# Two-layer relational graph block on one core: the source sort moved from the second dense stage into the first edge stage

## The chip, the cores and the metric

The kernel runs on one core of a Trainium2 chip (trn2). The metric is the device time of one execution in microseconds. The kernel before was run three times: median 4821.69 us, 4817.64 to 4833.87. All numbers in the profile come from one further execution under the profiler.

## The reference, cut to what matters

N = 100000 nodes of 128 floats, E = 50000 edges with a source, a destination and one of 8 relations. Both graph layers work on normalised rows.

```python
h = relu(layernorm(x))
for l in (0, 1):                       # relational layers, no relu behind the last
    xW   = einsum('ni,rio->rno', h, W[l])
    agg  = segment_sum(xW[etype, src], etype * N + dst)
    agg  = agg / max(count of the segment, 1)      # mean over each (relation, dst)
    h    = agg.sum over relations + h @ root[l] + bias[l]     # relu between layers
x = x + h
h = relu(layernorm(x)) @ weight        # attention layer, 4 heads of 32
alpha = leaky_relu(e_src[src] + e_dst[dst])        # softmax over edges of one src
x = x + segment_sum(softmax(alpha) * h[dst], src) + bias
```

## The kernel before, in words

**Stages.** The program is a row of blocks with a barrier between each two. (1) `edge_keys` and `dst_sort`: the edges get a key relation x 2^17 + destination, and a bitonic network sorts 65536 keys with their sources as values. (2) `dense_first`: all rows of x are normalised, turned and multiplied with `root[0]`, 98 blocks of 1024 rows, into `y_scratch`. (3) `rgcn_edges` with layer 0: adds the edge messages to `y_scratch`. (4) `dense_second`: the same for `root[1]` plus the residual, from `y_scratch` into `out`. (5) `rgcn_edges` with layer 1: messages added to `out`. (6) `gat_scores`, `gat_softmax`, `gat_edges`: the attention layer, over the edges in the order of their source.

**The sort network.** 2^16 keys lie as 128 partitions x 512. There are 136 compare stages; those between partitions are done after TensorE has turned the matrix (14 turns). In `dst_sort` VectorE (lines 566 to 568) computes per stage the comparison, the minimum and the maximum of the key halves, then two predicated copies of the values (lines 589 and 591). ScalarE (line 609) saves one half of the values ahead of them. The second sort, of the same edges by source (`network` and `src_order`), runs on VectorE alone (lines 259 to 269) and is cut into 443 pieces, so that it can be woven into another stage: `order_schedule` gives each of the 98 blocks of `dense_second` up to 6 pieces, which are two compare stages, and ends a block's share where TensorE has to turn.

**An edge stage.** 398 tiles of 128 edges (each relation padded to full tiles) stand in 100 groups of four. For each group VectorE normalises the gathered rows (layer 0 alone) and builds matrices `Sw` of equal keys (line 1292), TensorE sums the rows of equal destinations (line 1341) and multiplies with the relation's weights (line 1350), ScalarE copies each result, and GpSimd adds the messages to DRAM with one indirect DMA per tile (line 1260). The ring of messages holds four groups.

**Gates.** Two scatters that add to one row must not be in flight together. At most three are in flight. SyncE clears tiles one by one (`clear`, lines 1232 to 1242): tile t waits until t-3 has landed, and for the landing of t-1 and t-2 if t is among the first six, if the relation changes at t, or if t opens a group with the key on which the last group ended. For t from 6 on the counts to wait for are read from a list `gate_a`, which `dst_order` computes during `dense_first`.

**Rows for the edge stages.** While a dense stage runs, GpSimd gathers the source rows of 97 of the 100 groups, four indirect DMAs each (line 916). The first `KEPT` groups (30 and 38) stay in SBUF; the others go through a ring of four buffers to `spool_scratch`. SyncE's queue puts them there (`put_away`, line 932); in `dense_second` it stands in that queue behind the loads of the same block (lines 1093 and 1095), from block 38 on. In the edge stage SyncE loads them back (line 1229), in order with the clearing of tiles, four groups ahead. The last three groups are gathered at the start of the edge stage (line 1267).

Of the kernel before, what the change touches and what calls it, by code (L numbers as in the profile page):

```python
# [13 lines left out]
D = 128  # L14
# [3 lines left out]
P = 128  # L18
# [10 lines left out]
U = 4  # L29
# [10 lines left out]
NB = 98  # L40
# [3 lines left out]
KEPT = (30, 38)  # L44
# [3 lines left out]
BLOCK_PIECES = 6  # L48
# [5 lines left out]
def gnn_program(nc, x, src, dst, etype, w_rel, roots, biases, w_gat, att, b_gat, out):  # L54
# [12 lines left out]
    with ctx:  # L67
# [99 lines left out]
        key_c, gat_c, own_c, put_c = [sb(name, [P, TC]) for name in ("key_c", "gat_c", "own_c", "put_c")]  # L167
        with nc.sbuf_tensor("early_1", [P, KEPT[1] * U, D], f32) as early:
            with (phase_semaphores(nc, ctx) as phase,
                  src_order(nc, phase, chain_of, ps, ident, dump, K_c, V_c, psgn, pstep,  # L170
                            key_c, gat_c, own_c, put_c, up_c, down_c) as order):
# [254 lines left out]
def edge_keys(nc, sem, chain_of, ps, ones, src, dst, etype, psgn, pstep, dump, count_i, K, V, K_c, V_c):  # L426
# [6 lines left out]
    with ExitStack() as st:  # L433
# [18 lines left out]
        def gpsimd(pool):  # L452
# [3 lines left out]
            pool.iota(count_i[:, 0, :], pattern=[[16, CT // FLIGHT], [0, FLIGHT]], base=0, channel_multiplier=0).then_inc(s_io, 1)  # L456
# [67 lines left out]
def dst_sort(nc, sem, ps, ident, K, V, psgn, pstep, key_a, gat_i):  # L524
# [7 lines left out]
    with ExitStack() as st:  # L532
        m = st.enter_context(nc.sbuf_tensor("n_m", [P, 2, FREE // 2], i32))
        kept = st.enter_context(nc.sbuf_tensor("n_kept", [P, FREE // 2], f32))
        keyed, moved, settled, kept_ready = sem("n_keyed"), sem("n_moved"), sem("n_settled"), sem("n_kept_ready")
# [6 lines left out]
        def vector(dve):  # L542
# [13 lines left out]
            for n, (k, turned, flip, turn) in enumerate(stages):  # L556
# [1148 lines left out]
```

## Time and profile before

| what | value |
|---|---|
| median of 3 runs | 4821.69 us |
| profiled execution, its own time | 4857.96 us |
| its span | 4856.1 us |
| VectorE busy | 2808.0 us (58%) |
| GpSimd busy | 3268.8 us (67%) |
| TensorE matmul busy | 2886.1 us (59%) |
| ScalarE busy | 1606.4 us (33%) |
| DMA moved | 614.83 MB, mean 127 GB/s |

Times of stages are counted from the span's start. The page's second part cuts the span into 40 slices and gives each engine's busy share in tenths. In groups of instructions the name of an output stands left of the arrow, with ring numbers left out: `e_` marks an edge stage, `d_` a dense stage, `K_a` and `V_a` are keys and values of the destination sort, `K_c` and `V_c` those of the source sort. PE is TensorE, DVE VectorE, ACT ScalarE, POOL GpSimd, SP SyncE; a q behind a name is the engine's queue.

### The profile page before, as it was taken

To read this page: it belongs to the slowest core of one execution; us is meant where nothing else is said; L and a number is where in the kernel's file an instruction comes from. 1 tells how busy PE (TensorE), PEld (TensorE's weight loads), DVE (VectorE), ACT (ScalarE), POOL (GpSimd) and SP (SyncE) were. 2 spreads that over 40 slices of the span, in tenths; PEclk is the share of its full clock that TensorE was granted. 3 is DMA by queue.
4 is the path that set the end of the run, shared out by engine and by line. 5 is a ranking of instruction groups with operands and counts; after the bars stand their busy time and mean duration, and the time that the engine had idled before them with its cause. 6 is when DMAs were issued, how large, how long until landed. Compare 5 with 4: busy or idle time off the path is not lost. (4 is left out here: it accounts for less than half of the span.)

```text
span 4856.1 us, 65610 instructions
## 1 busy us (share of the span) xinstructions
PE 2886.1 (59%) x15279; PEld 2429.8 (50%) x15279; DVE 2808.0 (58%) x9069; ACT 1606.4 (33%) x3704; POOL 3268.8 (67%) x2785
## 2 busy tenths in 40 slices
PE   0116666665556456456666565637777777538886
PEld 0015666443444345456544344436666666537775
DVE  9988777543444379798433233324444444488886
ACT  1237888333333312112211111125555555400000
POOL 0017677677777777887577777777777777427776
PEclk9998989888888878778888778855555555569998
DMA  1017899334444478789533444423333333224443
GB/s 35 0 40 229 297 310 305 63 34 55 63 63 66 52 261 292 242 305 364 175 33 33 58 62 65 63 53 104 105 104 104 104 105 107 77 65 154 153 153 112
DMA packets 345406, 614.83 MB, mean 127 GB/s; under 512 B 63039, under 2 KB 168118, under 8 KB 344886
## 3 DMA queue, kind: packets, MB, share of 16 engines
q1 hardware_dynamic: 153174, 378.68, 23.0%
q0 software_dynamic: 177856, 181.84, 21.3%
q10 hardware_dynamic: 14112, 51.39, 2.7%
q8 instruction: 93, 1.52, 0.1%
q14 instruction: 171, 1.40, 0.1%
HBM read 344.53 MB, written 267.12 MB: 126 GB/s over the span
## 5 line engine op out<-in xcount | busy, mean ns | idle before, releaser
L1341 PE MATMUL ps<-e_Sw,e_hid 128*128 128x512 f32 (+3 forms) x1600 | 671.8, 579 | 587.6 <-ACT e_hid L1305 291.2
L1392 POOL DMA_INDIRECT s_xin<-out,s_gidx x784 | 747.8, 954 | 247.9 <-issue 228.6
L1341 PEld LDWEIGHTS ps<-e_Sw,e_hid 128*128 128x128 f32 x1600 | 380.2, 249 | 881.3 <-issue 406.8
L1260 POOL DMA_INDIRECT out<-e_msg,put_i x398 | 627.0, 1575 | 206.0 <-issue 140.8
L1260 POOL DMA_INDIRECT y_scratch<-e_msg,put_i x398 | 618.3, 1554 | 209.0 <-issue 140.0
L1599 POOL DMA_INDIRECT out<-g_msg,g_pidx x392 | 387.2, 988 | 252.5 <-DVE g_msg L1639 138.7
L1292 DVE TENSOR_SCALAR e_Sw<-ps,key_a,w_a 128x512 f32<-128x512 f32 (+3 forms) x800 | 433.0, 604 | 191.9 <-PE ps L1333 191.7
L1424 DVE TENSOR_TENSOR s_hid<-s_xin,bias_bc 128x1024 f32<-128x1024 f32 x98 | 121.1, 1235 | 506.3 <-DMA s_xin<-out,s_gidx 506.3
L916 POOL DMA_INDIRECT early<-in_x,gat_i x120 | 116.5, 971 | 376.8 <-issue 376.8
L1468 PE MATMUL ps<-ident,s_hid 128*128 128x128 f32 x784 | 192.7, 427 | 274.1 <-ACT s_hid L898 274.1
L1476 PE MATMUL ps<-wg,s_hidT 128*128 128x128 f32 x784 | 305.4, 493 | 67.3 <-ACT s_hidT L1449 67.3
L916 POOL DMA_INDIRECT d_grow<-y_scratch,gat_i x236 | 293.6, 1244 | 71.9 <-issue 67.4
L898 ACT ACTIVATE s_hid<-s_hid,s_nbias,s_rstd 128x128 f32<-128x128 f32 x784 | 312.0, 480 | 46.2 <-DVE s_nbias L883 46.2
L1667 PE MATMUL ps<-g_gs,g_S 128*128 128x128 f32 x1960 | 272.1, 300 | 80.2 <-DVE g_msg L1639 76.1
L916 POOL DMA_INDIRECT d_grow<-in_x,gat_i x268 | 252.8, 943 | 97.2 <-issue 79.6
L898 ACT ACTIVATE d_hid<-d_xin,d_nbias,d_rstd 128x128 f32<-128x128 f32 x784 | 310.9, 481 | 0.0
L1138 ACT ACTIVATE d_hidT<-ps,b_col 128x512 f32<-128x512 f32 x196 | 127.2, 685 | 539.6 <-PE ps L1160 396.2
L1667 PEld LDWEIGHTS ps<-g_gs,g_S 128*128 128x128 f32 x1960 | 254.3, 211 | 95.3 <-issue 88.7
L1468 PEld LDWEIGHTS ps<-ident,s_hid 128*128 128x128 f32 x784 | 153.7, 223 | 282.7 <-ACT s_hid L898 179.3
L1055 PE MATMUL ps<-root,d_hidT 128*128 128x128 f32 x1568 | 230.4, 308 | 100.4 <-DVE d_yo L1012 100.1
L1168 PE MATMUL ps<-root,d_hidT 128*128 128x128 f32 x1568 | 245.5, 323 | 64.3 <-DVE d_yo L1127 64.3
L1350 PE MATMUL ps<-W,e_CT 128*128 x1600 | 251.3, 307 | 41.9 <-issue 41.7
(290 smaller groups left out, 6478.5 us busy)
## 6 DMA issues: line engine op xcount, KB each, us to landing
d_xin<-in_x SPq DMA_DIRECT2D x98, 512.0 KB, 5.9
y_scratch<-d_yo SPq DMA_DIRECT2D x98, 512.0 KB, 3.9
d_xin<-y_scratch SPq DMA_DIRECT2D x98, 512.0 KB, 7.1
d_rin<-in_x SPq DMA_DIRECT2D x98, 512.0 KB, 7.1
out<-d_yo ACTq DMA_DIRECT2D x98, 512.0 KB, 5.7
spool_scratch<-d_grow SPq DMA_DIRECT2D x126, 256.0 KB, 6.0
e_back<-spool_scratch SPq DMA_DIRECT2D x126, 256.0 KB, 2.7
o_scratch<-s_xin SPq DMA_DIRECT2D x98, 256.0 KB, 2.1
```

The lines of the kernel that those rows point to most:

```text
L898: last = nc.scalar.activation(hid[s][:, r, :], x[s][:, r, :], mybir.ActivationFunctionType.Relu, bias=nbias[s][:, r:r + 1], scale=rstd[s][ ...
L916: nc.gpsimd.indirect_dma_start(to[:, u, :], None, table, bass.IndirectOffsetOnAxis(ap=gat_i[:, t:t + 1], axis=0)).then_inc(done, 16)
L1168: mm = nc.tensor.matmul(ps[4 + 2 * (s % 2) + k][:, r * D:(r + 1) * D], hidT[s % 2][:, k * 4 + r, :], root, start=True, stop=True)
L1260: nc.gpsimd.indirect_dma_start(target, bass.IndirectOffsetOnAxis(ap=put_i[:, t:t + 1], axis=0), msg[b % RING][:, t % U, :], None, compute_ ...
L1292: eq = v.tensor_scalar(Sw[s % 2][:, u, u * P:GRP], ps[s % 2][:, u * P:GRP], key_a[:, t:t + 1], w_a[:, t:t + 1], ALU.is_equal, ALU.mult)
L1341: mm = nc.tensor.matmul(ps[2 + s % 2][:, u * P:GRP], hid[s % 2][:, u, :], Sw[s % 2][:, u, u * P:GRP], start=u == 0, stop=u == U - 1)
L1350: mm = nc.tensor.matmul(ps[4 + s % 2][:, u * P:(u + 1) * P], CT[s % 2][:, u, :], W[:, layer, bass.ds(rel[u] * D, D)], start=True, stop=True)
L1392: nc.gpsimd.indirect_dma_start(xin[s][:, side * U + u, :], None, rows, bass.IndirectOffsetOnAxis(ap=gidx[s][:, side, u:u + 1], axis=0)).th ...
L1468: t = nc.tensor.transpose(ps[2 * (s % 2) + k][:, u * P:(u + 1) * P], hid[s][:, k * U + u, :], ident[:, :])
L1476: nc.tensor.matmul(ps[4 + s % 2][:, u * D:(u + 1) * D], hidT[s % 2][:, u, :], wg[:, 0:D], start=True, stop=True)
L1599: nc.gpsimd.indirect_dma_start(target, bass.IndirectOffsetOnAxis(ap=pidx[s][:, u:u + 1], axis=0), msg[s][:, u, :], None).then_inc(put[s], 16)
L1667: mm = nc.tensor.matmul(ps[2 + s % 2][:, to * D:(to + 1) * D], S[s % 2][:, u, to * P:(to + 1) * P], gs[s % 2][:, u, :], start=to == 0, sto ...
```

## The change

- **Sort reordered.** In `dst_sort` the maximum of the keys is issued behind the first predicated copy, except in stages before or behind a turn or with a sign flip. There the maximum comes ahead of it and the flip between the two copies. The first copy waits for the comparison and for ScalarE's copy, not for the keys.
- **Gates by key ranges.** At a change of relation tile t waits for t-1 or t-2 only if its highest destination is at least the lowest of that tile. The list now also serves tiles 1 to 5. `dst_order` turns the last column of each tile's keys for it. Counts start at 16, since the first three gathers of the stage signal the same semaphores as the scatters.
- **Source sort moved.** `src_order` runs beside `rgcn_edges` of layer 0, in its 100 groups, up to 6 pieces behind `Sw` of a group, with two PSUM banks of its own, and no longer beside `dense_second`.
- **Loads moved.** The spooled groups are loaded from ScalarE's queue instead of SyncE's, behind the copy of the collected rows.
- **Kept groups.** 27 and 43 instead of 30 and 38.

```diff
-KEPT = (30, 38)
+KEPT = (27, 43)
...
-BLOCK_PIECES = 6
+GROUP_PIECES = 6
...
+        key_c, gat_c, own_c, put_c = [sb(name, [P, TC]) for name in ("key_c", "gat_c", "own_c", "put_c")]
...
+            with (phase_semaphores(nc, ctx) as phase,
+                  src_order(nc, phase, chain_of, ps[6:8], ident, dump, K_c, V_c, psgn, pstep,
+                            key_c, gat_c, own_c, put_c, up_c, down_c) as order):
+                rgcn_edges(nc, phase, ps, ident, x, y_dram, W, 0, bias_bc, epsc, key_a, w_a, gat_i, put_i, rel_a, gate_a, early, spool, order)
...
-                rgcn_edges(nc, phase, ps, ident, x, y_dram, W, 0, bias_bc, epsc, key_a, w_a, gat_i, put_i, rel_a, gate_a, early, spool)
...
-                  src_order(nc, phase, chain_of, ps, ident, dump, K_c, V_c, psgn, pstep,
-                            key_c, gat_c, own_c, put_c, up_c, down_c) as order):
-                dense_second(nc, phase, ps, ident, y_dram, x, out, root[:, 1, :], bias_bc, b0_col, gat_i, early, spool, order)
+                dense_second(nc, phase, ps, ident, y_dram, x, out, root[:, 1, :], bias_bc, b0_col, gat_i, early, spool)
             with phase_semaphores(nc, ctx) as phase:
-                rgcn_edges(nc, phase, ps, ident, y_dram, out, W, 1, bias_bc, epsc, key_a, w_a, gat_i, put_i, rel_a, gate_a, early, spool)
+                rgcn_edges(nc, phase, ps, ident, y_dram, out, W, 1, bias_bc, epsc, key_a, w_a, gat_i, put_i, rel_a, gate_a, early, spool, None)
...
-            pool.iota(count_i[:, 0, :], pattern=[[16, CT // FLIGHT], [0, FLIGHT]], base=0, channel_multiplier=0).then_inc(s_io, 1)
+            pool.iota(count_i[:, 0, :], pattern=[[16, CT // FLIGHT], [0, FLIGHT]], base=16, channel_multiplier=0).then_inc(s_io, 1)
...
+                cur = 1 - cur
                 settle_keys()
-                v.tensor_tensor(swap, ka, kb, ALU.is_gt)
+                v.tensor_tensor(swap, ka, kb, ALU.is_gt).then_inc(compared, 1)
                 v.tensor_tensor(low, ka, kb, ALU.min)
-                new_keys(v.tensor_tensor(high, ka, kb, ALU.max))
-                cur = 1 - cur
+                keys_first = turned or turn or flip is not None
+                if keys_first:
+                    high_keys = v.tensor_tensor(high, ka, kb, ALU.max)
+                    if turn and flip is None:
+                        high_keys.then_inc(asked, 1)
+                    else:
+                        new_keys(high_keys)
+                dve.wait_ge(compared, n + 1)
+                dve.wait_ge(kept_ready, n + 1)
+                v.copy_predicated(va, swap, vb).then_inc(moved, 1)
+                if not keys_first:
+                    new_keys(v.tensor_tensor(high, ka, kb, ALU.max))
                 if flip is not None:
...
+                        flipped = v.tensor_scalar(kk, kk, -1.0, None, ALU.mult)
...
-                        new_keys(v.tensor_scalar(K[cur][:, :], K[cur][:, :], sign, None, ALU.mult))
-                if turn:
-                    asks += 1
-                    settle_keys()
-                    dve.sem_inc(asked, 1)
-                dve.wait_ge(kept_ready, n + 1)
-                settle_keys()
-                v.copy_predicated(va, swap, vb).then_inc(moved, 1)
+                        flipped = v.tensor_scalar(K[cur][:, :], K[cur][:, :], sign, None, ALU.mult)
+                    if turn:
+                        flipped.then_inc(asked, 1)
+                    else:
+                        new_keys(flipped)
+                asks += turn
                 dve.wait_ge(moved, n + 1)
                 v.copy_predicated(vb, swap, kept[:, :].rearrange("p (b k) -> p b k", k=k)).then_inc(settled, 1)
...
-                    of = bank_v
                     act.wait_ge(values_turned, turns)
-                    nc.scalar.activation(V[:, :], bank_v[:, :], ACT.Copy)
                 else:
                     act.wait_ge(settled, n + 1)
-                nc.scalar.activation(kept[:, :].rearrange("p (b k) -> p b k", k=k), halves(of[:, :], k)[0],
-                                     ACT.Copy).then_inc(kept_ready, 1)
+                of = bank_v if turned else V
+                copied = nc.scalar.activation(kept[:, :].rearrange("p (b k) -> p b k", k=k), halves(of[:, :], k)[0], ACT.Copy)
+                if turned:
+                    copied = nc.scalar.activation(V[:, :], bank_v[:, :], ACT.Copy)
+                copied.then_inc(kept_ready, 1)
...
+            link(v.tensor_copy(hi_i[:, :].rearrange("o (g u) -> o u g", u=U),
+                               bank_v[0:1, :].rearrange("o (u g) -> o u g", u=U)[:, :, 0:GA]))
...
+            link(v.tensor_scalar(hi_i[:, :], hi_i[:, :], NODE_PAD, None, ALU.bitwise_and))
+            v.tensor_copy(hi[:, :], hi_i[:, :])
...
             for n in range(FLIGHT - 1):
-                last = v.tensor_tensor(gate_a[:, n, 2 * FLIGHT:TA], eq[:, 2 * FLIGHT:TA],
-                                       count[:, 0, 2 * FLIGHT - 1 - n:TA - 1 - n], ALU.add)
-            link(last)
+
+                d = n + 1
+                v.memset(gate[:, 0:d], 0.0)
+                v.tensor_tensor(meet[:, d:TA], hi[:, d:TA], node[0:1, 0:TA - d], ALU.is_ge)
+                link(v.tensor_tensor(gate[:, d:TA], rel[:, d:TA], rel[:, 0:TA - d], ALU.is_gt))
+                link(v.tensor_tensor(gate[:, d:TA], gate[:, d:TA], meet[:, d:TA], ALU.mult))
+                if n == 0:
+                    link(v.tensor_tensor(same[:, :, 0:1], same[:, :, 0:1], over[:, :, :], ALU.max))
+                link(v.tensor_scalar(gate[:, d:TA], gate[:, d:TA], 16.0, None, ALU.mult))
+                v.memset(gate_a[:, n, 0:d], 16.0)
+                link(v.tensor_tensor(gate_a[:, n, d:TA], gate[:, d:TA], count[:, 0, 0:TA - d], ALU.add))
...
-            nc.tensor.transpose(bank_k[:, 0:P], up_a[:, 0:P], ident[:, :]).then_inc(turned, 1)
+            nc.tensor.transpose(bank_k[:, 0:P], up_a[:, 0:P], ident[:, :])
+            for c in range(U):
+                last = nc.tensor.transpose(bank_v[0:1, c * P:(c + 1) * P], K[0][:, (c + 1) * P - 1:(c + 1) * P], ident[:, :])
+            last.then_inc(turned, 1)
...
-                    for _ in range(pieces[b]):
-                        next(order[0])
...
-            return 16 * len(range(m, tiles, FLIGHT))
+            return 16 + 16 * len(range(m, tiles, FLIGHT))
...
+                return xin[n][:, :, :], (gathered[n], 16 * (U - FLIGHT if n == 0 else U))
...
-                def load(n):
-                    sp.dma_start(back[n % BACK][:, :, :], spool[n, :, :, :]).then_inc(back_loaded[n % BACK], 16)
-
-                def clear(t):
+                for m in range(FLIGHT):
+                    sp.wait_ge(put[m], landed_by(0, m))
+                for t in range(TILES):
                     if t >= FLIGHT:
                         sp.wait_ge(put[t % FLIGHT], landed_by(t - FLIGHT + 1, t % FLIGHT))
-                    if t < 2 * FLIGHT:
-                        for before in range(max(t - FLIGHT + 1, 0), t):
-                            sp.wait_ge(put[before % FLIGHT], landed_by(before + 1, before % FLIGHT))
-                    else:
-                        least = [sp.value_load(gate_a[0:1, n, t:t + 1], min_val=16, max_val=16 * TILES) for n in range(FLIGHT - 1)]
-                        for n in range(FLIGHT - 1):
-                            sp.wait_ge(put[(t - 1 - n) % FLIGHT], least[n])
-                            sp.sem_inc(passed_gate, 1)
+                    least = [sp.value_load(gate_a[0:1, n, t:t + 1], min_val=16, max_val=16 * (TILES + 1)) for n in range(min(t, FLIGHT - 1))]
+                    for n in range(len(least)):
+                        sp.wait_ge(put[(t - 1 - n) % FLIGHT], least[n])
+                        sp.sem_inc(passed_gate, 1)
                     sp.sem_inc(cleared, 1)
-
-                for n in range(min(BACK, SPOOL[layer])):
-                    load(n)
-                for b in range(GA):
-                    if b in first[kept:] and first.index(b) - kept + BACK < SPOOL[layer]:
-                        sp.wait_ge(hid_ready, b + 1)
-                        load(first.index(b) - kept + BACK)
-                    for t in range(b * U, min((b + 1) * U, TILES)):
-                        clear(t)
...
+                                                     ).then_inc(put[u] if n == 0 and u < FLIGHT else gathered[n], 16)
...
+                    if b == late[0]:
+                        for m in range(FLIGHT):
+                            dve.wait_ge(put[m], landed_by(0, m))
...
+                    for _ in range(pieces[b]):
+                        next(order[0])
...
+                def load(n):
+                    act.dma_start(back[n % BACK][:, :, :], spool[n, :, :, :]).then_inc(back_loaded[n % BACK], 16)
+
+                def load_again(j, s, b):
+                    if b in first[kept:] and first.index(b) - kept + BACK < SPOOL[layer]:
+                        act.wait_ge(hid_ready, b + 1)
+                        load(first.index(b) - kept + BACK)
...
+                for n in range(min(BACK, SPOOL[layer])):
+                    load(n)
+                unrolled(GA, (0, norm), (1, copy_C), (0, load_again), (2, copy_messages))
...
+                def source_turns(j, s, b):
+                    if b in serve:
+                        next(order[1])
+                unrolled(GA, (0, keys), (1, collect), (1, source_turns), (2, transform))
```

## Rows read from the trace of the kernel before

**Rows 1.** Windows by stage: length, busy time (instructions) per engine, clock, DMA share, GB/s
```profile
340.00:863.00 523.00, 343.62 (x2370) 311.02 (x2370) 385.58 (x2026) 423.65 (x1079) 369.34 (x388) 0.90 0.84 280
863.00:1716.00 853.00, 489.50 (x2000) 336.27 (x2000) 365.47 (x1400) 291.68 (x700) 629.63 (x410) 0.82 0.42 53
1716.00:2360.00 644.00, 376.64 (x2479) 357.39 (x2479) 544.83 (x1177) 127.16 (x196) 492.10 (x388) 0.80 0.86 304
2360.00:3214.00 854.00, 498.62 (x2000) 342.66 (x2000) 277.17 (x500) 162.05 (x300) 638.28 (x410) 0.80 0.41 50
```
**Rows 2.** Groups: line, engine, operation, count | busy us, mean ns | idle before, releasers
```profile
L1260 POOL DMA_INDIRECT out<-e_msg,put_i x398 | 627.0, 1575 | 206.0 <-issue 140.8 <-SPq L1242 65.2
L1260 POOL DMA_INDIRECT y_scratch<-e_msg,put_i x398 | 618.3, 1554 | 209.0 <-issue 140.0 <-SPq L1242 68.7 <-ACT e_msg L1323 0.3
```
**Rows 3.** Timeline of GpSimd and SyncE, first edge stage: start, length, instruction, idle before
```profile
889.10 1.57 POOL L1260 DMA_INDIRECT y_scratch<-e_msg,put_i  x1 [4.84 <-SPq L1242]
...
995.59 1.55 POOL L1260 DMA_INDIRECT y_scratch<-e_msg,put_i  x1 [2.64 <-SPq L1242]
...
1178.93 0.32 SPq L1229 DMA_DIRECT2D e_back<-spool_scratch  x1
...
1209.85 1.55 POOL L1260 DMA_INDIRECT y_scratch<-e_msg,put_i  x1 [0.80 <-SPq L1242]
```
**Rows 4.** Groups of GpSimd's gathers in the dense stages
```profile
L916 POOL DMA_INDIRECT d_grow<-y_scratch,gat_i x236 | 293.6, 1244 | 71.9 <-issue 67.4 <-DMA spool_scratch<-d_grow 4.6
L916 POOL DMA_INDIRECT d_grow<-in_x,gat_i x268 | 252.8, 943 | 97.2 <-issue 79.6 <-DMA spool_scratch<-d_grow 17.6
L916 POOL DMA_INDIRECT early<-y_scratch,gat_i x152 | 198.5, 1306 | 63.1 <-issue 53.1 <-POOLq L196 10.0
```
**Rows 5.** Groups of VectorE in the second dense stage
```profile
L1127 DVE TENSOR_TENSOR d_yo<-ps,d_rin 128x512 f32<-128x512 f32 x196 | 127.3, 685 | 16.4 <-PE ps L1168 15.4
L1115 DVE TENSOR_TENSOR d_rin<-d_rin,d_bsum 128x1024 f32<-128x1024 f32 x98 | 120.9, 1233 | 71.9 <-DMA d_rin<-in_x 71.6
...
L261 DVE COPY l_dv<-V_c 128x256 f32<-128x256 f32 x136 | 40.0, 294 | 0.0
```
**Rows 6.** Timeline of the destination sort, VectorE and ScalarE
```profile
206.73 0.73 DVE L589 COPY_PREDICATED V_a<-n_m,V_a 128x256 f32<-128x256 int32 x1
...
219.48 0.45 DVE L591 COPY_PREDICATED V_a<-n_m,n_kept 128x256 f32<-128x256 int32 x1
219.82 0.42 DVE L566 TENSOR_TENSOR n_m<-K_a 128x256 int32<-128x256 f32 x1
219.96 0.42 ACT L609 ACTIVATE n_kept<-V_a 128x256 f32<-128x256 f32 x1 [1.59 <-DVE V_a L591]
...
221.02 0.43 DVE L589 COPY_PREDICATED V_a<-n_m,V_a 128x256 f32<-128x256 int32 x1
221.48 0.43 DVE L591 COPY_PREDICATED V_a<-n_m,n_kept 128x256 f32<-128x256 int32 x1
```
**Rows 7.** Windows in the second dense stage behind the last sort operation
```profile
2266.00:2300.00 34.00, 21.72 (x164) 20.54 (x162) 23.15 (x36) 7.71 (x12) 26.07 (x27) 0.89 0.99 359
2300.00:2350.00 50.00, 34.60 (x229) 32.79 (x230) 22.41 (x29) 12.52 (x20) 28.84 (x27) 0.84 1.00 384
```
**Rows 8.** Waits of SyncE's queue: us in total, times, longest us
```profile
SPq L932 <- DMA d_grow<-y_scratch,gat_i: 295.9, 55, 35.5
```
**Rows 9.** Timeline of VectorE, first groups of the first edge stage
```profile
869.03 2.16 DVE L1292 TENSOR_SCALAR e_Sw<-ps,key_a,w_a 128x512 f32<-128x512 f32 x4
...
873.14 2.16 DVE L1292 TENSOR_SCALAR e_Sw<-ps,key_a,w_a 128x512 f32<-128x512 f32 x4
```
**Rows 10.** Timeline of VectorE and GpSimd in the second dense stage
```profile
2011.23 0.41 DVE L267 TENSOR_TENSOR K_c<-K_c 128x256 f32<-128x256 f32 x1
...
2011.23 5.78 POOL L916 DMA_INDIRECT d_grow<-y_scratch,gat_i  x1 [0.30 <-issue]
...
2016.11 1.29 DVE L1127 TENSOR_TENSOR d_yo<-ps,d_rin 128x512 f32<-128x512 f32 x2
```

More of the change, by code:

```diff
@@ L674, in vector @@
             v.tensor_copy(over[:, :, 0], bank_k[0:1, 0:GA])
+            link(v.tensor_copy(hi_i[:, :].rearrange("o (g u) -> o u g", u=U),
+                               bank_v[0:1, :].rearrange("o (u g) -> o u g", u=U)[:, :, 0:GA]))
             rel = relf[:, :, :].rearrange("o g u -> o (g u)")
-            eq = same[:, :, :].rearrange("o g u -> o (g u)")
+            gate = same[:, :, :].rearrange("o g u -> o (g u)")
             v.tensor_copy(count[:, :, :], count_i[:, :, :])
-            link(v.tensor_copy(reli[:, :], key_a[0:1, :]))
+            v.tensor_copy(reli[:, :], key_a[0:1, :])
+            link(v.tensor_scalar(hi_i[:, :], hi_i[:, :], NODE_PAD, None, ALU.bitwise_and))
+            v.tensor_copy(hi[:, :], hi_i[:, :])
             link(v.tensor_scalar(reli[:, :], reli[:, :], KSHIFT, None, ALU.logical_shift_right))
@@ L683, in vector @@
             v.tensor_copy(rel_a[:, :], rel)
-            v.memset(eq[:, 0:1], 1.0)
-            link(v.tensor_tensor(eq[:, 1:TA], rel[:, 1:TA], rel[:, 0:TA - 1], ALU.is_equal))
-            link(v.tensor_scalar(eq, eq, -1.0, 1.0, ALU.mult, ALU.add))
-            link(v.tensor_tensor(same[:, :, 0:1], same[:, :, 0:1], over[:, :, :], ALU.max))
-            link(v.tensor_scalar(eq, eq, 16.0, None, ALU.mult))
-            v.memset(gate_a[:, :, 0:2 * FLIGHT], 16.0)
-            for n in range(FLIGHT - 1):
-                last = v.tensor_tensor(gate_a[:, n, 2 * FLIGHT:TA], eq[:, 2 * FLIGHT:TA],
-                                       count[:, 0, 2 * FLIGHT - 1 - n:TA - 1 - n], ALU.add)
-            link(last)
+            for n in range(FLIGHT - 1):
+                d = n + 1
[8 more added lines that the diff above has]
+                link(v.tensor_tensor(gate_a[:, n, d:TA], gate[:, d:TA], count[:, 0, 0:TA - d], ALU.add))
             wv = wg[:, 0:D].rearrange("p (h f) -> p h f", h=H)
@@ L757, in src_order @@
     v = nc.vector
-    bank_k, bank_v = ps[2], ps[3]
+    bank_k, bank_v = banks
     with ExitStack() as st:
@@ L1062, in _, with dense_second @@
                 unrolled(NB, (0, turn), (1, products), (0, list_turns))
-def dense_second(nc, sem, ps, ident, inp, res, outp, root, bias_bc, b0_col, gat_i, early, spool, order):
+def dense_second(nc, sem, ps, ident, inp, res, outp, root, bias_bc, b0_col, gat_i, early, spool):
     f32 = mybir.dt.float32
@@ L1085, in dense_second @@
         bias_ready, started = sem(nm + "bias"), sem(nm + "started")
-        pieces, serve = order_schedule(NB, BLOCK_PIECES, 4)
         with nc.Block() as block:
@@ L1170, in products @@
                         mm.then_inc(prod[s], 1)
-                def source_turns(j, s, b):
-                    if b in serve:
-                        next(order[1])
-                unrolled(NB, (0, turn), (1, products), (2, source_turns))
+                unrolled(NB, (0, turn), (1, products))
 def rgcn_edges(nc, sem, ps, ident, rows, target, W, layer, bias_bc, epsc, key_a, w_a, gat_i, put_i, rel_a,
-               gate_a, early, spool):
+               gate_a, early, spool, order):
     f32 = mybir.dt.float32
@@ L1189, in rgcn_edges @@
     LR = len(late)
+    pieces, serve = order_schedule(GA, GROUP_PIECES, 4) if order else ([0] * GA, [])
     with ExitStack() as st:
@@ L1218, in source @@
                 n = late.index(b)
-                return xin[n][:, :, :], (gathered[n], 16 * U)
+                return xin[n][:, :, :], (gathered[n], 16 * (U - FLIGHT if n == 0 else U))
             n = first.index(b) - kept
```

15 lines of the change are left out of this document (5 added, 10 removed).

## The prediction, made before the changed kernel was run

> **What bounds the kernel now.** I read the page first (busy shares, slices), then the windows cut at the stage borders, because the shares of the span mean little here: five stages follow one another with a barrier between them, and each has its own limit [rows 1]. The stages the change touches are: the destination sort (to 340 us, VectorE alone), the first dense stage (340 to 863), the first edge stage (863 to 1716), the second dense stage (1716 to 2360) and the second edge stage (2360 to 3214). Everything after 3214 us is left as it is.
>
> Then the groups of instructions per stage, and the timeline, for the limit of each.
> - In the edge stages GpSimd sets the end. It issues 398 scatters of 1.55 us with 0.30 us of issuing between most of them [rows 2]: 398 x 1.855 = 738 us of the 854, and its idle time beyond the 0.30 is 87 us in the first and 84 us in the second edge stage. That idle time is SyncE not having cleared the next tile [rows 3].
> - In the second dense stage GpSimd gathers the rows of the next stage. The same instruction takes 0.943 us in the first dense stage; here 388 of them take 293.6 + 198.5 = 492.1 us [rows 4], 126 us above 388 x 0.944. VectorE is busy 544.8 of 644 us, of which the dense work is 127.3 + 120.9 us and the source sort the other 296 us [rows 1, 5].
>
> **Part by part.**
>
> *Destination sort.* A stage of the network is now: compare, minimum, maximum, first copy, second copy, period 2.00 us (219.48 to 221.48) [rows 6]. Behind the maximum the first copy waits for the new keys to settle: 0.33, 0.34, then 0.53 us, then 0.46 and 0.34 for the copies. The new order puts the maximum between the two copies, so that it fills the wait for the first copy, and the first copy waits only for the comparison and for ScalarE's copy. ScalarE starts 0.03 us behind the end of the second copy and takes 0.42 [rows 6]: from the issue of the second copy 0.45 + 0.03 + 0.42 + about 0.06, thus the first copy could start 0.96 us after it, and VectorE gets there at 0.34 + 0.34 + 0.34 = 1.02. The new period is 1.02 + 0.34 (first copy) + 0.34 (maximum) = 1.70, a gain of 0.30. With halves of 1 or 2 elements the copies take 0.73 instead of 0.43 [rows 6]; the old period is 2.00 + 0.30 + about 0.2 = 2.5, the new one 1.26 (now ScalarE decides: 0.73 + 0.03 + 0.44 + 0.06) + 0.53 + 0.34 = 2.13, a gain of 0.37. Of 136 stages some 75 are of the first kind and 25 of the second: 22.5 + 9.3 = 32 us. The 15 stages with a sign flip gain the settling wait and the flip under the first copy, 0.4 each = 6 us; 7 more before a turn 0.18 each = 1; the 14 after a turn wait for TensorE and ScalarE as before. Sum -39 us. Bounds: -25 (the ScalarE copy decides everywhere) to -45.
>
> *First dense stage.* The key ranges add some ten small operations on one partition and four transposes, about 6 us on VectorE at one point of one block. VectorE is busy 385.6 of 523 us and GpSimd's 388 gathers set the pace [rows 1]; 27 kept groups instead of 30 change where rows go and not how many. +1 us, bounds 0 to +6.
>
> *Second dense stage.* The sort leaves: VectorE falls from 544.8 to 249 us. What is late next? GpSimd: 388 x 1.245 = 483 us plus delays. The DMA engines: the stage moves 644 us x 304 GB/s = 196 MB [rows 1], 5 spooled groups fewer make 194.5. Behind the last sort operation (near 2260 us) the engines are already the limit: share 0.99 at 359 GB/s with gathers under way, 1.00 at 384 [rows 7]. 194.5 MB at 359 GB/s are 542 us, and start and end add some 12: 554 instead of 644, so -90 us. It cannot be much better, as the engines are full. It can be less if SyncE still stalls on GpSimd: it waited 295.9 us in all for gathered rows, 35.5 at the longest [rows 8], because putting group n away stands in its queue ahead of the loads of the next block. 43 kept groups leave that stall (GpSimd 44 x 5.1 = 224 us against 43 blocks at about 5.1), but by the sum above GpSimd is not later than the DMA engines. Bounds -60 to -115.
>
> *Both edge stages: gates.* Tiles 1 to 5 wait each for the one before to land (the first costs 4.84 - 0.30, the others near 2.2), and so does the first tile of each of the relations 2 to 8 (995.59: 2.64 - 0.30) and each group of four that begins with the key the last one ended on [rows 3]. I counted them from the reference's inputs: seven relation borders and eight such groups, and all twenty stand as long gaps at just these tiles in both stages. A relation border now waits only if the new tile's highest node reaches the lowest of the tile before, which is never so (low nodes follow high ones). 13.5 + 7 x 2.35 = 30 us go in each stage; the eight stay. Since GpSimd is the limit and the messages are four groups ahead, they are saved in full where no other engine takes over.
>
> *Both edge stages: loads.* SyncE needs about 1.4 us from a landing to the next clearance, two reads of the gate list among it, and each load of a spooled group puts 0.32 us ahead of it [rows 3]; gaps as at 1209.85 (0.80 - 0.30) follow. Beyond the gates the gaps sum to 38 us, a third as dense before the first load as after it. On ScalarE's queue (busy 291.7 of 853 and 162.1 of 854 us [rows 1]) the loads hide beside its copies: -16 us in each stage (bounds 0 and -25). ScalarE's wait for its own last operation costs a few tenths in each group, hidden by the ring of four messages.
>
> So the second edge stage gains 30 + 15 = 45 us (bounds -29 to -55).
>
> *First edge stage: the sort comes in.* VectorE needs 4.11 us for a group when nothing holds it (869.03 to 873.14) [rows 9]. Six pieces are two stages, 3.9 us, up to 4.9 with a flip or a turn: 8.0 to 9.0 us. 83 of 100 groups carry pieces. GpSimd needs 4 x 1.855 = 7.42 a group. So the two engines come close to each other: VectorE 83 x 4.11 + 296 = 637 us, GpSimd 83 x 7.42 = 616 plus what holds it. And there is something that holds it: in the second dense stage gathers took up to 5.78 us while VectorE sorted. One began with VectorE's sort run at 2011.23 and ended 0.9 us after VectorE came to an operation out of PSUM at 2016.11 [rows 10]; fourteen such took over 4 us. After the sort GpSimd's mean is 54.9 us / 54 = 1.02 [rows 7], 28 us too many for 388, so the sort's part is about 98 us. In the edge stage 4.1 us of each group are VectorE operations beside which scatters ran at 1.55, so the lockstep that repeated 5.78 us is rarer; I take half, +50 (bounds 0 and +98), and +5 for groups in which VectorE is later. From the length before: 853 - 30 - 16 + 50 + 5 = 862. From GpSimd's own work: 20 to the first scatter, 738, eight gates 19, other gaps 20, 50, and 8 at the end = 855. I take the middle, 858, which is +5. Bounds -45 to +60.
>
> The Trainium skill, page "SBUF — State Buffer", section "Who interferes with whom", speaks against this part: GpSimd cannot write the descriptors of its DMAs while VectorE runs a two-port copy between SBUF tiles, and is blocked for the whole instruction. Its rule would charge only the copies and sign flips of the sort, at most 136 x 0.29 [rows 5] + 7 = 46 us, which would leave the time at 4650; the trace has a gather blocked across eleven instructions, 4.8 us at a time [rows 10], so the measurement goes further than the rule, and the sum stands on the rows.
>
> *Sum.* -39 + 1 + 5 - 90 - 45 = -168 us. The profiled execution took 4857.96 us, its span 4856.1, 36 us over the median of the runs (4821.69). It would become 4690, and the median 4821.7 - 168 = 4654 us.
>
> **Rivals.**
> 1. *GpSimd is held more, but not always* (20%). The lockstep repeats, or VectorE with 8.4 to 9 us a group becomes the bound of the sorted groups: 83 groups at 9.1 are 755, and 17 at 7.5 + 28 make 911, +58. Then -39 + 1 + 58 - 80 - 45 = -105: 4717 us. For it: fourteen long gathers. Against it: few pieces in 15 of the groups, and the ring lets the engines average.
> 2. *The second dense stage stays near its length* (9%), since SyncE's order ties the loads to the gathers: 600 instead of 554, sum -122: 4700 us. For it: 295.9 us of waiting. Against: share 0.99 without the sort.
> 3. *Slower: each sort run shuts GpSimd out* (5%). Sort runs have no operation from PSUM, so a scatter that begins with one waits all of it: 80 runs x 3.9 = 312 us in the first edge stage, which GpSimd bounds, so the ring gives none of it back. Sum -168 - 50 + 312 = +94: 4916 us. It decides the sign from 50 + 168 = 218 us of shut-out in all, 2.7 us a run. Against it: 374 of the 388 gathers took under 4 us beside a nearly full VectorE.
> 4. *The sort's reorder and the gates bring half, since each meets the next wait* (8%): 4654 + 20 + 25 = 4699.
> 5. *No lock in the edge stage* (8%): 4654 - 50 = 4604.
>
> **From here the numbers.** My forecast holds with 50%: 4654 us, own range 4615 to 4695. The range for 8 in 10 takes in rivals 1, 2 and 4 in part and 5: 4595 to 4735. This kernel's runs spread 0.3%, which is what a measurement tells from no change. Faster by more than 0.3%: all cases but the third and a little of the first, 94%; same 1%; slower 5%.
>
> **What would show it.** Sort: first transposes to the end of the stage near 300 instead of 340 us, period 1.70. Edge stages: gaps over 2 us only at eight tiles; the second 805 to 815 us long. First edge stage: its length 810 to 915, scatters over 1.6 us only while the sort runs, and whether GpSimd or VectorE has less idle time. Second dense stage: gathers near 0.95 us, DMA share over 0.95, length 540 to 565. The prediction is wrong if scatters in the first edge stage average over 2.2 us, or if the second dense stage is over 600 us.

## The result and the profile after

The changed kernel takes 4768.28 us (median of 4, 4759.03 to 4773.25) against 4827.78 us for the kernel before on the same chip: ratio 0.9865, 95% interval 0.9817 to 0.9912. It is faster, as forecast, but by 60 us and not by 168, and outside the range of 4595 to 4735. Its profiled execution took 4759.03 us, 99 us less than the one of before.

Windows of the kernel after, cut at first gather, first scatter, first gather, first scatter (columns as in [rows 1]; the stages are shifted, so the lengths are compared in the table below):

```profile
298.00:852.00 554.00, 356.00 (x2417) 319.12 (x2418) 410.72 (x2106) 430.77 (x1097) 381.88 (x400) 0.89 0.81 269
852.00:1747.00 895.00, 506.16 (x2085) 348.00 (x2083) 646.93 (x2215) 286.83 (x682) 721.71 (x398) 0.82 0.40 50
1747.00:2315.00 568.00, 344.65 (x2414) 322.69 (x2415) 253.69 (x316) 131.89 (x206) 415.01 (x400) 0.83 0.90 345
2315.00:3127.00 812.00, 469.71 (x1939) 320.92 (x1937) 265.02 (x485) 155.73 (x291) 629.12 (x400) 0.84 0.42 49
```

| stage, by GpSimd's first DMAs | before | after | change | predicted |
|---|---|---|---|---|
| start to first gather (destination sort) | 340.7 | 298.3 | -42.4 | -39 |
| to first scatter (first dense stage) | 542.0 | 553.8 | +11.8 | +1 |
| to first gather (first edge stage) | 837.0 | 895.1 | +58.1 | +5 |
| to first scatter (second dense stage) | 657.3 | 568.1 | -89.2 | -90 |
| to the score stage (second edge stage) | 841.9 | 811.4 | -30.5 | -45 |
| the rest, unchanged | 1637.3 | 1630.4 | -6.9 | 0 |
| sum, profiled executions | 4856.1 | 4757.1 | -99.0 | -168 |

GpSimd's groups of the kernel after, in the order scatters of the first and the second edge stage, gathers of the second dense stage (answering [rows 2, 4]):

```profile
L1258 POOL DMA_INDIRECT y_scratch<-e_msg,put_i x398 | 721.7, 1813 | 169.9 <-issue 147.6 <-SPq L1249 15.3 <-ACT e_msg L1335 7.0
L1258 POOL DMA_INDIRECT out<-e_msg,put_i x398 | 628.8, 1580 | 173.5 <-issue 155.7 <-SPq L1249 16.3 <-ACT e_msg L1335 1.5
L933 POOL DMA_INDIRECT d_grow<-y_scratch,gat_i x216 | 222.0, 1028 | 66.2 <-issue 62.0 <-DMA spool_scratch<-d_grow 4.3
L933 POOL DMA_INDIRECT early<-y_scratch,gat_i x172 | 181.2, 1053 | 68.8 <-issue 58.6 <-POOLq L196 10.2
```

Two numbers will be read from such rows for every kernel below. The **held time** is the busy time above that of undisturbed scatters (1.555 us each) or gathers (0.944 us each): 721.7 - 398 x 1.555 = 103 us in the first edge stage, where it was zero [rows 2]; in the second dense stage 403.2 - 388 x 0.944 = 37 us, where it was 126 [rows 4]. The **gaps** are the idle time above 0.30 us a scatter, that is above 119 us; behind the first scatter they fell from 90 to 44 us in the first edge stage and from 87 to 54 in the second (the prediction had read 87 and 84 for the two starting values).

The sort's new order shows as designed. In the timeline of VectorE after, a stage of the narrow kind and one of the wide kind (answering [rows 6]); the maximum, L580, now stands between the copies L578 and L600:

```profile
196.05 0.43 DVE L578 COPY_PREDICATED V_a<-n_m,V_a 128x256 f32<-128x256 int32 x1
196.39 0.42 DVE L580 TENSOR_TENSOR K_a<-K_a 128x256 f32<-128x256 f32 x1
196.72 0.43 DVE L600 COPY_PREDICATED V_a<-n_m,n_kept 128x256 f32<-128x256 int32 x1
197.06 0.42 DVE L567 TENSOR_TENSOR n_m<-K_a 128x256 int32<-128x256 f32 x1
197.40 0.42 DVE L568 TENSOR_TENSOR K_a<-K_a 128x256 f32<-128x256 f32 x1
197.73 0.72 DVE L578 COPY_PREDICATED V_a<-n_m,V_a 128x256 f32<-128x256 int32 x1
198.25 0.47 DVE L580 TENSOR_TENSOR K_a<-K_a 128x256 f32<-128x256 f32 x1
198.62 0.72 DVE L600 COPY_PREDICATED V_a<-n_m,n_kept 128x256 f32<-128x256 int32 x1
```

Copy to copy the first takes 1.68 us (196.05 to 197.73), 1.70 predicted.

The loss of the first edge stage is in scatters like this one (timelines of GpSimd and VectorE after):

```profile
882.41 1.55 POOL L1258 DMA_INDIRECT y_scratch<-e_msg,put_i  x1 [0.31 <-issue]
884.27 4.88 POOL L1258 DMA_INDIRECT y_scratch<-e_msg,put_i  x1 [0.30 <-issue]
889.46 1.55 POOL L1258 DMA_INDIRECT y_scratch<-e_msg,put_i  x1 [0.30 <-issue]
...
883.12 0.86 DVE L1294 TENSOR_SCALAR e_Sw<-ps,key_a,w_a 128x256 f32<-128x256 f32 x2
883.89 0.42 DVE L267 TENSOR_TENSOR K_c<-K_c 128x256 f32<-128x256 f32 x1
...
887.31 0.43 DVE L265 COPY_PREDICATED V_c<-l_m,V_c 128x256 f32<-128x256 int32 x1
887.64 0.87 DVE L878 BATCH_NORM_STATS2 e_stats<-early 128x6 f32<-128x128 f32 x4
```

The scatter begins 0.38 us after the start of the sort's run of twelve operations and is over at 889.15. That is 1.51 us after VectorE starts its next operation, so nearly all of the scatter's own 1.55 us lies behind the run.

### The profile page after: what moved, and what is told of

It is laid out like the page before. It is cut to its first block and busy times, and to the rows that moved or that the text cites. A ratio compares the mean times of both kernels' runs of the same rounds, so it can differ in the third digit from the quotient of the medians.

```text
span 4757.1 us, 65683 instructions
## 1 busy us (share of the span) xinstructions
PE 2847.5 (60%) x15283; PEld 2388.9 (50%) x15283; DVE 2785.6 (59%) x9079; ACT 1607.3 (34%) x3704; POOL 3280.6 (69%) x2785
## 5 line engine op out<-in xcount | busy, mean ns | idle before, releaser
L1258 POOL DMA_INDIRECT y_scratch<-e_msg,put_i x398 | 721.7, 1813 | 169.9 <-issue 147.6
L1335 ACT ACTIVATE e_msg<-ps 128x512 f32<-128x512 f32 x200 | 119.0, 595 | 991.3 <-DMA out<-e_msg,put_i 609.1
L933 POOL DMA_INDIRECT d_grow<-in_x,gat_i x280 | 264.9, 946 | 111.5 <-issue 84.3
L933 POOL DMA_INDIRECT early<-in_x,gat_i x108 | 104.9, 972 | 325.6 <-issue 325.6
L1072 PE MATMUL ps<-root,d_hidT 128*128 128x128 f32 x1568 | 233.2, 311 | 106.3 <-DVE d_yo L1029 106.2
L1131 DVE TENSOR_TENSOR d_rin<-d_rin,d_bsum 128x1024 f32<-128x1024 f32 x98 | 120.4, 1229 | 288.7 <-DMA d_rin<-in_x 288.7
L1174 PE MATMUL ps<-ident,d_xin 128*128 128x128 f32 x784 | 123.4, 308 | 262.8 <-DMA d_xin<-y_scratch 262.8
```

Source lines behind the costliest of these rows:

```text
L933: nc.gpsimd.indirect_dma_start(to[:, u, :], None, table, bass.IndirectOffsetOnAxis(ap=gat_i[:, t:t + 1], axis=0)).then_inc(done, 16)
L1072: mm = nc.tensor.matmul(bank[:, r * D:(r + 1) * D], hidT[s % 2][:, k * 4 + r, :], root, start=True, stop=True)
L1258: nc.gpsimd.indirect_dma_start(target, bass.IndirectOffsetOnAxis(ap=put_i[:, t:t + 1], axis=0), msg[b % RING][:, t % U, :], None, compute_ ...
```

## The experiments

Twelve runs. Stage lengths below are of the profiled execution, cut as in the table above; the edits are shown in outline. The runs were timed on several chips of one kind, so beside each median stands its ratio to the kernel before on the same chip, with a 95% interval.

**The kernel before once more**, unchanged.

> The kernel before, unchanged, timed and profiled once more, to see which stage carries the 30 to 36 us that its profiled execution had over the median of its runs. Theory: the second dense stage, where the number of gathers held for 5.8 us beside the source sort is a matter of phase: its length then differs from 657 us (first gather to first scatter) by 20 us or more while every other stage repeats within 5 us. Rival: the attention stages or the clock of TensorE; then those differ and the second dense stage repeats within 5 us. The ratio is 1 within 0.3%.

Median 4830.51 (10 runs, 4805.89 to 4849.53), ratio 0.9992 (0.9970 to 1.0013). The profiled execution took 4849.53, again above the median, and its second dense stage 653.4 us (held 120), all other stages within 4 us of the first profile. The second dense stage differed by 4 us where I had expected 20 or more, and no other stage carried the difference either: this pair didn't show what a shorter execution looks like.

**The sort's order alone.** Edit: `dst_sort` of the changed kernel in the kernel before.

> The kernel before with the new order of the destination sort alone. The profile of the changed kernel has the first gather 42.4 us earlier, at 298.3. If this step is as it looks, the gain is 42 us, ratio 0.991, first gather near 298 us. Rival: the dense stage behind it gives some of it back (it was 12 us longer in the changed kernel); then the first scatter comes less than 35 us earlier than at 882.6.

Median 4783.94, ratio 0.9910 (0.9879 to 0.9942). First gather at 298.3, first scatter 43.5 us earlier: the step keeps its 42 us. The second dense stage, the same code as before, took 615.3 us with 85 us held. Together with the others (657.3 at 126, 653.4 at 120) this is one line: the stage follows the held time. In all fourteen profiles of this study the stage less its held time is 529 to 535 us. The executions of kernels that sort beside the gathers spread widely: 4805.89 to 4849.53 and, here, 4768.47 to 4814.76. That this is a matter of how sort runs and gathers happen to fall together is likely, but not shown.

**The source sort back in the second dense stage**, all else as changed.

```diff
+KEPT = (27, 42)
-    src_order(..., ps[6:8], ...) around rgcn_edges(layer 0)
+    src_order(..., ps[2:4], ...) around dense_second
```

> The changed kernel with the source sort put back beside the second dense stage (42 kept groups, since 43 do not fit beside the sort's tiles). Theory: the sort costs GpSimd 103 us of longer scatters in the first edge stage, and there is nothing else that the move costs there: first scatter to last falls from 883 to 780 to 790 us, and the second dense stage is again 80 to 90 us longer, so that the move as a whole is worth nearly nothing: this kernel is within 15 us of the changed one. Rival: VectorE's share of the groups costs the time in the edge stage; then scatters fall to 1.55 us but the stage stays over 820 us.

Median 4732.00, ratio 0.9789 (0.9762 to 0.9815): 36 us *faster* than the changed kernel, more than the 15 us I allowed. First edge stage 797.8 us (-97), held time zero, gaps 50; second dense stage 636.9 (+69, held 104); first dense stage 544.2 (-10). So the move of the sort by itself costs. In the edge stage the held time explains the loss: the stage is 97 us shorter, the held time 103, and the gaps 6 us larger. Its scatters, with no sort beside them:

```profile
L1264 POOL DMA_INDIRECT y_scratch<-e_msg,put_i x398 | 618.3, 1554 | 169.8 <-issue 149.8 <-SPq L1255 18.7 <-ACT e_msg L1341 1.3
```

**The one-input copy as a two-input maximum**, in `network`.

```diff
-    ready = result(v.tensor_copy(kept, va))
+    ready = result(v.tensor_tensor(kept, va, va, ALU.max))
```

> The changed kernel with the sort's one-input copy between SBUF tiles replaced by a maximum of the half with itself, a two-input operation: the same values. Rival theory, from the Trainium skill (SBUF — State Buffer, Who interferes with whom): only the copy and the sign flips shut GpSimd out of its descriptor writes. Then nearly all 103 us of longer scatters go and the first edge stage shortens by 70 to 90 us, even though VectorE has 136 x 0.14 = 19 us more. Theory: any run of SBUF to SBUF operations of the sort shuts GpSimd out; then the scatters stay long, 100 to 120 us in sum, and the stage is as long or up to 15 us longer.

Median 4791.59, ratio 0.9906 (0.9877 to 0.9935). Held time in the first edge stage went up, 749.8 - 618.9 = 131 us, the stage by 27 us to 922.2. Both are more than the theory allowed (100 to 120 us, and up to 15 us). The rival theory falls all the same: without the one-input copies the loss is larger, not gone. Only the sort's few sign flips are left of the operations that the rival blamed.

**Extra runs of one kind of operation.** The kernel with the sort in the dense stage, and in 80 groups of its first edge stage, behind `Sw`, a run of 4.0 us whose result nobody uses.

```diff
+    if layer == 0 and b < 80:
+        for i in range(12):
+            fill = v.tensor_tensor(fc[:, i * 256:(i + 1) * 256], fa[:, :], fb[:, :], ALU.max)
```

> The kernel with the sort in the second dense stage, and in each of the first 80 groups of the first edge stage one extra run of 12 two-input maxima between SBUF tiles (128x256, 4.0 us), whose result nobody uses. Theory: this alone shuts GpSimd out; longer scatters sum to 80 us or more where there were none. Rival (only one-input copies shut it out): under 10 us.

> As before with 20 one-input copies between SBUF tiles (128x256, 0.20 us apart, 4.0 us a run) instead of the 12 maxima. Theory of the runs: the loss is as large, 80 us or more. If only two-input operations count, it is under 10 us; by the rule of the Trainium skill (SBUF — State Buffer, Who interferes with whom) it is the copies that count.

> As before with 12 predicated copies between SBUF tiles (128x256, mask all zero, about 4.0 us a run). It tells whether the third kind of operation in the sort counts as well: 80 us or more if any SBUF to SBUF operation with two inputs does, under 10 us if not.

One execution each: 4940.11, 4963.87 and 4948.38 us, the first edge stage 1010.9, 1032.1 and 1013.9 us against 797.8 of the base. Scatters of the first edge stage in the three, maxima, copies and predicated copies:

```profile
L1269 POOL DMA_INDIRECT y_scratch<-e_msg,put_i x398 | 853.0, 2143 | 152.7 <-issue 144.0 <-ACT e_msg L1355 4.8 <-SPq L1260 3.9
```
```profile
L1269 POOL DMA_INDIRECT y_scratch<-e_msg,put_i x398 | 869.0, 2183 | 158.5 <-issue 144.9 <-SPq L1260 8.1 <-ACT e_msg L1355 5.5
```
```profile
L1269 POOL DMA_INDIRECT y_scratch<-e_msg,put_i x398 | 852.6, 2142 | 156.1 <-issue 145.0 <-SPq L1260 6.3 <-ACT e_msg L1355 4.8
```

Held 234, 250 and 234 us where the base has none. With the maxima 78 scatters in 80 groups were held, 3.0 us each; one in the timelines of GpSimd and VectorE of that kernel:

```profile
870.75 1.55 POOL L1269 DMA_INDIRECT y_scratch<-e_msg,put_i  x1 [0.30 <-issue]
872.61 4.20 POOL L1269 DMA_INDIRECT y_scratch<-e_msg,put_i  x1 [0.30 <-issue]
877.12 1.55 POOL L1269 DMA_INDIRECT y_scratch<-e_msg,put_i  x1 [0.30 <-issue]
...
871.28 4.11 DVE L1317 TENSOR_TENSOR e_fc<-e_fa,e_fb 128x256 f32<-128x256 f32 x12
875.30 0.87 DVE L878 BATCH_NORM_STATS2 e_stats<-early 128x6 f32<-128x128 f32 x4
```

It ends at 876.81, 1.51 us after VectorE starts its next operation, just like the one in the sort. All three kinds cost about the same in sum, but they don't hold alike. With maxima, and with predicated copies, all 78 scatters that began inside a run were held to its end, and none of the 77 that were under way when a run began lost anything. With copies 61 of the 72 under way were held, by 2.9 to 3.8 us, and ended as the run ended; one of them:

```profile
873.97 4.76 POOL L1269 DMA_INDIRECT y_scratch<-e_msg,put_i  x1 [0.30 <-issue]
...
874.49 4.12 DVE L1317 COPY e_fc<-e_fa 128x256 f32<-128x256 f32 x20
878.52 0.87 DVE L878 BATCH_NORM_STATS2 e_stats<-early 128x6 f32<-128x128 f32 x4
```

The Trainium skill, page "SBUF — State Buffer", section "Who interferes with whom", has this for the copy; for an operation with two SBUF inputs it infers that descriptor generation is not touched. For the copies the runs agree. For two inputs they agree only in that the 77 scatters under way went on; the 78 that began inside a run of maxima were held, and there the runs decide.

**Shorter runs.** In the changed kernel the six pieces of a group go two behind the statistics, two behind the moments, two behind `Sw`. Groups in which TensorE turns the matrix, and those right behind them, keep their one run, of 8 or 10 operations in most.

```diff
+    early_pieces = 2 if left == 6 and b - 1 not in serve else 0
     norm_stats(...)
+    for _ in range(early_pieces): next(order[0])
     norm_moments(...)
+    for _ in range(early_pieces): next(order[0])
+    left -= 2 * early_pieces
```

> The changed kernel with the six pieces of a group in three runs of two (behind the statistics, behind the moments, behind Sw) instead of one run of six. Theory: a scatter that begins in a run is held to the run's end, so the time lost per run grows with the square of its length; three runs of 1.3 us cost a third of one of 3.9: longer scatters sum to 35 to 50 us instead of 103, the first edge stage is 50 to 65 us shorter than the changed kernel's 895, and the whole is near 4710. Rival: the loss depends on the sort's work and not on how it is cut; then the sum stays over 85 us.

Median 4699.54, ratio 0.9732 (0.9698 to 0.9765). Scatters busy 652.0, held 33 us, first edge stage 825.9. 69 of the 97 us are back by the place of the same operations:

```profile
L1258 POOL DMA_INDIRECT y_scratch<-e_msg,put_i x398 | 652.0, 1638 | 169.7 <-issue 147.6 <-SPq L1249 16.0 <-ACT e_msg L1342 6.1
```

**Still shorter runs**, one piece at each of six places, three of them between the `Sw` operations.

```diff
-    early_pieces = 2 if left == 6 and b - 1 not in serve else 0
+    woven = layer == 0 and left == 6 and b - 1 not in serve
+    early_pieces = int(woven)
     ...
+        if woven and u < U - 1: next(order[0]); left -= 1
```

> Pieces one by one (runs of two operations, 0.67 us): one behind the statistics, one behind the moments, one between each two of the four Sw operations, one behind them. Theory of held scatters: the held time falls again, from 33 to 10 to 20 us, and the first edge stage is 10 to 20 us shorter than 825.9. Rival: a scatter needs a longer stretch without such operations than 0.54 us of one Sw operation, so that it is held across several runs; then the sum rises above 60 us and the stage is longer than 850.

Median 4696.44, ratio 0.9717 (0.9682 to 0.9751); held 31 us, stage 827.1. Neither theory: more scatters are disturbed (103 instead of 79, by 0.31 instead of 0.42 us), with the same sum. Some 8 or 9 us of the sum in both kernels fall in the runs of 8 and 10 operations that neither edit cuts.

**A later start of the sort**, in the fourth group, from the kernel with three runs.

```diff
-    order_schedule(GA, GROUP_PIECES, 4)
+    pieces, serve = order_schedule(GA - 3, GROUP_PIECES, 4)
+    pieces, serve = [0] * 3 + pieces, [b + 3 for b in serve]
```

> Three runs a group, the sort's pieces starting in the fourth group instead of the first. Theory: the first scatter waits for the message of group 0, which stands behind the sort pieces of groups 0 to 2 (6.7 us of GpSimd's idle time in the changed kernel); it comes 6 us earlier, and the whole gains 4 to 7 us, which is about what the rounds can resolve. Rival: nothing, as the same sort work then falls into later groups that GpSimd bounds.

Median 4700.04, ratio 0.9722 (0.9687 to 0.9757). The first scatter comes 7 us earlier and the edge stage is 8 us longer (833.6, held 42): the whole gains nothing, as the rival had it.

**The loads back on SyncE's queue**, from the kernel with three runs.

```diff
     for t in range(TILES):                       # SyncE
+        b = t // U
+        if t % U == 0 and b in first[kept:] and ...:
+            sp.wait_ge(hid_ready, b + 1)
+            load(first.index(b) - kept + BACK)
-    unrolled(GA, (0, norm), (1, copy_C), (0, load_again), (2, copy_messages))
+    unrolled(GA, (0, norm), (1, copy_C), (2, copy_messages))
```

> Three runs a group, with the spooled groups loaded from SyncE's queue again as in the kernel before. My prediction's step: the move to ScalarE saves 15 us in each edge stage, so this one is 30 us slower than 4699.5. Theory now: the gaps come from SyncE's reads and late landings, whichever queue issues the load, so it is within 10 us of 4699.5.

Median 4717.92, ratio 0.9760 (0.9724 to 0.9796), 18 us above 4699.54 with intervals that overlap. First edge stage 838.4 (+12.5, gaps 52 for 45), second 814.5 (-0.8, gaps 55 for 56). The load instruction is worth about 8 us of gaps in one stage and nothing in the other. My step had 16 in each (15 in the sum). The 18 us in all lie between the two forecasts, 30 and less than 10, and about half of the profiled difference falls in stages that the edit doesn't touch.

**SyncE reads its gates ahead.** From the kernel with three runs:

```diff
-    if t >= FLIGHT: sp.wait_ge(put[t % FLIGHT], ...)
     least = [sp.value_load(gate_a[0:1, n, t:t + 1], ...) for n in ...]
+    if t >= FLIGHT: sp.wait_ge(put[t % FLIGHT], ...)
```

> Three runs a group, and SyncE reads the two gate counts of tile t before it waits for tile t-3 to land, not after. Theory: SyncE needs 1.28 us from a landing to the clearance and GpSimd 0.7 us more, so three tiles in flight take 3.3 + 2.0 of the 5.56 us that three scatters last, and any landing 0.3 us late leaves a gap; the reads are 1.06 us of it. Gaps beyond the eight gates, 25 to 35 us in each edge stage, then fall to under 12, and the kernel gains 30 to 50 us over the one with three runs a group (4699.5). Rival: the gaps come from elsewhere (late landings of more than 1.3 us, late messages); then the gain is under 10 us.

Median 4648.93, ratio 0.9620 (0.9586 to 0.9654), the fastest kernel of the study: 51 us by two reads that change places with a wait. Its scatters:

```profile
L1258 POOL DMA_INDIRECT y_scratch<-e_msg,put_i x398 | 649.2, 1631 | 147.6 <-SPq L1249 78.5 <-issue 63.1 <-ACT e_msg L1342 6.1
L1258 POOL DMA_INDIRECT out<-e_msg,put_i x398 | 632.3, 1589 | 142.9 <-SPq L1249 79.6 <-issue 63.3
```

Gaps 22 and 24 us, of which the eight gates are 19; edge stages 800.9 and 784.3 (-25 and -31). So what the edge stages lose beside the scatters' own time and the gates is the way of a clearance from landing to GpSimd, and most of it could be taken off by its place in the program.

## Why the prediction was wrong, step by step

- **Destination sort: right.** -42.4 for -39; alone it gave 0.9910.
- **First dense stage: too small.** +11.8 for +1. From the first gather to the last is 5.9 us more (507.0 to 512.9); the other runs here had 504 to 512, with the same gathers, and the cause is not shown. And from there to the first scatter of the edge stage is 5.9 us more, because the message of the first group stands behind the sort pieces of three groups. I counted the moved pieces against the groups' pace and not against the filling of the pipeline. Starting later doesn't help, as shown.
- **First edge stage, "I take half, +50": the step that failed.** 103 us held, beyond the bound of 98 that I took from the dense stage. The mechanism was named, and the rows had the clue: one gather ended 0.9 us, its own length, behind the run [rows 10]. I read it as a lockstep of rare phase. It is common: 99 scatters of the changed kernel began inside a run of the sort, and 72 of them were lengthened. The 41 that waited for the run's end lost 82 of the 103 us, mostly in the 45 runs of twelve operations. Another 15 began their work while a predicated copy of the wide kind (0.72 us) ran and lost 14 us; 27 lost nothing. The runs of maxima have a stricter rule, 78 of 78 held to the end, and by it (3.0 us in each of the sort's 81 runs) the loss would have been some 240 us, by my estimate. Why the sort's runs let more scatters through is not shown. The rival with every run shutting GpSimd out (+312) was wrong in size: a scatter already under way beside maxima or predicated copies gets through, one that begins in mid-run waits for the rest only, and many of the sort's runs hold less than that. VectorE's share was no limit: it is busy 646.93 of 895 us.
- **Second dense stage: right in the profiled pair, wrong for the median, and right for a wrong reason.** -89.2 for -90, but against executions that were slow in just this stage. The held time fell by 89 us (126 to 37), which is the whole change. With the length following the held time (615 to 657 us in kernels that sort there), and the other stages' changes taken from the profiles, the medians' -59.5 leaves about 50 us for it: -59.5 + 42.4 - 11.8 - 58.1 + 30.5 + 6.9 = -49.6. I carried the profiled pair's difference over to the median of other executions. That the slower executions all owe it to this stage is inferred from three profiles, not shown for each run. Nor are the DMA engines what sets the length, as my sum had it (in the rows below the last three columns are TensorE's clock, the DMA share and GB/s):

```profile
1750.00:1920.00 170.00, 117.47 (x952) 110.43 (x952) 96.28 (x118) 51.04 (x81) 127.74 (x118) 0.97 1.03 412
1920.00:2000.00 80.00, 12.93 (x102) 12.17 (x101) 10.24 (x13) 5.86 (x10) 60.92 (x63) 0.61 0.40 132
2000.00:2270.00 270.00, 183.03 (x1177) 173.81 (x1177) 122.15 (x148) 63.45 (x98) 208.35 (x202) 0.81 1.01 384
```

  They are full at 412 GB/s in the first part (windows of the kernel after) and full again at 384 in the third, but in between SyncE's queue waits for the gather of the first group to be put away, as the waits of SyncE show (us, times, longest; answering [rows 8]):

```profile
SPq L949 <- DMA d_grow<-y_scratch,gat_i: 262.1, 54, 69.3
```

  The dense work stands for 69 us. GpSimd's 388 gathers run from 1747.3 to 2275.2 with hardly a pause: 403.2 us and 388 x 0.30 between them are 520 of the 528 us. They are the limit. The rival that named this order had a part of the mechanism, with 600 us for a stage that took 568. What another order of that queue is worth wasn't tried.
- **Gates: right.** Behind the first scatter, gaps over 2 us stand at the eight tiles, with one other (2.2 us, second stage).
- **Loads, "-16 us in each stage": the term mis-sized.** 8 us in one stage and none in the other. The second stage's gaps fell by 33 us, about what its gates are worth. The gaps that stayed came from SyncE's way from landing to clearance, about 1.3 us, of which the two reads take about 1.1; with the reads ahead of the wait the gaps fell to 22 and 24 us. The rows 3 view had it in plain sight (I even wrote "two reads of the gate list among it"), and I charged it to the 0.32 us of the load.

Sum of the shortfall in the profiled pair: 53 in the first edge stage, 14.5 in the second, 11 in the first dense stage, less 3 and 7 gained elsewhere: 69 us. The other 40 us between 99 and 59.5 are the profiled executions against the medians.

## What to carry to other kernels

Before moving VectorE work beside indirect DMAs, count the length of its uninterrupted SBUF-to-SBUF runs against the period of those DMAs, and not its busy share: the same 296 us of sorting held GpSimd for 103 us in runs of up to twelve operations (3.9 us) and for 33 us with most of them cut to four (1.3 us). When one long execution is the profile, find out which stage varies before taking a difference over to the median. And in a loop that clears work in flight, put every read that doesn't depend on the landing ahead of the wait for it.

## What the runs showed that I had not expected

- Two-input maxima, one-input copies and predicated copies between SBUF tiles all hold an indirect DMA on GpSimd: 234, 250 and 234 us in 80 runs of 4.0 us. The first and the third hold those that begin inside a run (78 of 78), the copies also those under way when it begins (61 of 72). Beside `Sw` (input from PSUM) and the statistics (one input, SBUF), scatters of the base stay at 1.554 us.
- Cutting from runs of two pieces to runs of one gave nothing more: 33 and 31 us held.
- The DMA queues moved 412 GB/s in a stretch where I had taken 359 to 384 for full.
